# q, k and v formed two steps ahead of the scores, with the first steps reordered

### What does this kernel compute?

```python
mod = (_silu(c) @ wmod).reshape(16, 6, 1, -1)
sa, ca, ga, sb, cb, gb = (mod[:, i] for i in range(6))
ga, gb = (sign(g) * max(abs(g), 0.25) for g in (ga, gb))
h = layernorm(x) * (1 + ca) + sa
x = x + ga * attention(h)        # 16 heads of 8, whole sequence of 256, q/k/v/out projections
h = layernorm(x) * (1 + cb) + sb
x = x + gb * ffn(h)

def ffn(x):
    xn = layernorm(x) * ln_g + ln_b
    abel = gelu(xn @ aw1 + ab1) @ aw2 + ab2
    moe = sum over 6 experts of w_e * (gelu(xn @ ew1[e] + eb1[e]) @ ew2[e] + eb2[e])   # top 2
    nonabel = moe @ expm(gens[0]) @ expm(gens[1]) @ expm(gens[2]) @ expm(gens[3])
    gate = sigmoid(concat(abel, nonabel) @ gc_w + gc_b)
    return x + abel * (1 - gate) + nonabel * gate
```

### What does the change do?

In step b, q, k and v are now those of entry b+2 and the normalised x is that of entry b+3, and step -4 is gone. On GpSimd the split of q and k now stands behind the normalisation and ahead of the split of the row maxima. On SyncE the eight DMAs of a stack now stand ahead of the two of the first half of the maxima. In the first steps the modulation is cut in two, the columns early and the rows late; the generators' scaling moves a step earlier; the series takes its ten terms in steps -2 and -1 where it had steps -1 and 0; ScalarE clears the v blocks and one stack, which GpSimd and VectorE had done; loads are reordered and the feed-forward weights load in two parts; and TensorE runs matmuls of ones by ones (`keep_busy`) into a bank nothing reads then. In the last block VectorE forms the difference that GpSimd had formed.

```diff
@@ iterations: every engine's order of steps
-            step(-4, -4, 0)
             step(-3, -3, 1)
             step(-2, -2, 2)
             between()
-        SERIES_AT = [(-1, n) for n in (4, 7, 10, 13)] + [(0, n) for n in (0, 2, 4, 6, 8, 10)]
+        SERIES_AT = [(-2, n) for n in (8, 10, 12)] + [(-1, n) for n in (0, 2, 4, 6, 8, 10, 12)]
@@ SyncE, step
+                if 0 <= f + 2 < BATCH:
+                    need(sp, split_ok, b + 3)
+                    if f <= 1:
+                        sp.wait_ge(stack_init[(u + 2) % BUFS], 2)
+                    stack_dma((u + 2) % BUFS)
                 if 0 <= f + 1 < BATCH:
                     max_dma(b + 1, (u + 1) % BUFS, 0)
-                if 0 <= f + 3 < BATCH:
-                    need(sp, split_ok, b + 4)
-                    if f <= 0:
-                        sp.wait_ge(stack_init[(u + 3) % BUFS], 2)
-                    stack_dma((u + 3) % BUFS)
+                if f == -2:
+                    sp.dma_start(w_ffn[:, CHUNKS * P:], a["w_ffn"][:, CHUNKS * P:]).then_inc(w_ffn_in, 16)
...
+                if f == -1:
+                    sp.dma_start(x_keep[:, 8:TILES, :], a["x"][8:TILES].rearrange("t p e -> p t e")).then_inc(x_in[2], 16)
+                if f == 0:
+                    sp.dma_start(w1, a["w_ffn"][:, 0:CHUNKS * P]).then_inc(w1_in, 16)
@@ GpSimd, step
+                if 0 <= f + 3 < BATCH:
+                    b3 = b + 3
+                    pool.wait_ge(stat_ok, b3 + 1)
...
+                    if f > -2:
+                        pool.tensor_tensor(xhat[:], x_keep[...], mv[...], ALU.subtract).then_inc(xsub_ok, 1)
+                        pool.wait_ge(xsub_ok, b3 - 1)
+                        pool.tensor_tensor(xhat[:], xhat[:], rstd[...], ALU.mult).then_inc(xhat_ok, 1)
+                if 0 <= f + 2 < BATCH:
+                    b2 = b + 2
+                    need(pool, qk_ok, b2 + 1)
+                    if f > -2:
+                        pool.wait_ge(stack_in[(u + 1) % BUFS], stacked(b + 1, (u + 1) % BUFS))
+                        settle(pool, p_settled)
+                        split_qk(pool, b2)
...
                 if 0 <= f + 1 < BATCH:
                     split_max(b + 1, (u + 1) % BUFS, 0)
-                if 0 <= f + 3 < BATCH:
-                    b3 = b + 3
-                    need(pool, qk_ok, b3 + 1)
-                    if f > -3:
-                        pool.wait_ge(stack_in[(u + 2) % BUFS], stacked(b + 2, (u + 2) % BUFS))
-                        settle(pool, p_settled)
-                        split_qk(pool, b3)
@@ ScalarE, ahead of the steps
+            fill(v_blocks[:].rearrange("p a t h w -> p (a t h w)"), 0.0).then_inc(v_blocks_clear, 1)
...
@@ TensorE
+            def keep_busy(n):
+                for _ in range(n):
+                    pe.matmul(smax_bank[0][:, 0:P], ones[:], ones[:], start=True, stop=True)
+            pe.wait_ge(const_ok, 2)
+            keep_busy(7)
...
                     if n == SLOT["x_turn"] and pre:
-                        pe.wait_ge(xhat_ok, b3 + 1)
-                        if f == -3:
-                            pe.wait_ge(mod_ok, 3)
-                            pe.wait_ge(bo_sum_ok, 1)
-                        need(pe, qk_ok, b3)
+                        if f == -2:
+                            keep_busy(7)
+                        pe.wait_ge(xhat_ok, b2 + 1)
+                        if f == -2:
+                            pe.wait_ge(c_t_ok, 1)
+                        need(pe, qk_ok, b2)
...
+                    if (f, n) == (-2, 2):
+                        keep_busy(6)
+                        modulation_cols()
+                        pe.wait_ge(gen_abs_ok, 1)
+                        pe.matmul(pv_bank[0][:], ones[:], gen_abs[:]..., start=True, stop=True).then_inc(gen_sums_done, 1)
...
+                    if f == -2 and n in (8, 10, 12):
+                        keep_busy(3)
@@ VectorE, last block
+                        if f == BLOCKS:
+                            dve.tensor_tensor(diff[:], acc[:, 1 - p], abel[:, 1 - p], ALU.subtract).then_inc(diff1, 1)
```

More of the change, by code:

```diff
@@ L114, in build @@
         mod_dram = nc.dram_tensor("mod_dram", (BATCH, 5, EMB), F32).ap()
-        x_keep = sb("x_keep", [P, TILES + TPB, EMB])
+        x_keep = sb("x_keep", [P, TILES, EMB])
         ident = sb("ident", [P, P])
@@ L247, in build @@
             sem(n) for n in ("c_in", "w_attn_in", "vec_in", "bcast_in", "gen_in", "w_ffn_in"))
-        eb2_in = sem("eb2_in")
+        eb2_in, w1_in = sem("eb2_in"), sem("w1_in")
         const_ok, ffn_const, diag_steps, parts_zero, v_blocks_clear = (
@@ L261, in build @@
             sem(n) for n in ("series_ok", "rot_turned_sq", "rot_t_sq_ok", "square_done", "square_steps", "rot_ok"))
-        bn_ok, stat_ok, var_ok, rstd_ok, xhat_ok, x_turned, x_pad, xsub_ok = (
-            sem(n) for n in ("bn_ok", "stat_ok", "var_ok", "rstd_ok", "xhat_ok", "x_turned", "x_pad", "xsub_ok"))
+        bn_ok, stat_ok, var_ok, rstd_ok, xhat_ok, x_turned, xsub_ok = (
+            sem(n) for n in ("bn_ok", "stat_ok", "var_ok", "rstd_ok", "xhat_ok", "x_turned", "xsub_ok"))
         h_ok, qk_done, qk_ok, qk_high_ok, split_ok, v_done = (
@@ L359, in _ @@
             sp.dma_start(vec_rows[:], a["vec_rows"]).then_inc(vec_in, 16)
+            sp.dma_start(w_attn[:].rearrange("p j e -> p (j e)"), a["w_attn"]).then_inc(w_attn_in, 16)
             sp.dma_start(gen[:], a["gens"].rearrange("g i j -> i g j")).then_inc(gen_in, 16)
-            sp.dma_start(w_attn[:].rearrange("p j e -> p (j e)"), a["w_attn"]).then_inc(w_attn_in, 16)
+            sp.dma_start(x_keep[:, 2:8, :], a["x"][2:8].rearrange("t p e -> p t e")).then_inc(x_in[1], 16)
             sp.dma_start(bcast[:], a["bcast"].to_broadcast([P, NB])).then_inc(bcast_in, 16)
[L363 to L368, removed]
             def max_dma(b, u, r):
@@ L384, in step @@
             def step(b, f, u):
+                if f == -1:
+                    sp.wait_ge(mod_rows_steps, 7)
+                    sp.dma_start(mod_dram, mod_rows[:]).then_inc(mod_rows_stored, 16)
                 if f == BATCH - 3:
@@ L438, in _ @@
             pool.wait_ge(const_ok, 4)
+            pool.memset(q_stack[:, 0].bitcast(F32), 0.0).then_inc(stack_init[0], 1)
             for g in range(NG):
@@ L487, in step @@
                     front(0, 0)
[L488 to L493, removed]
+                if 0 <= f + 3 < BATCH:
+                    b3 = b + 3
+                    pool.wait_ge(stat_ok, b3 + 1)
+                    need(pool, x_turned, b3)
@@ L500, in step @@
[L500 to L512, removed]
@@ L513, in step @@
-                if f == -3:
-                    pool.memset(k_stack[:, 3].bitcast(F32), 1.0).then_inc(stack_init[3], 1)
-                    pool.memset(q_stack[:, 3].bitcast(F32), 0.0).then_inc(stack_init[3], 1)
+                    pool.wait_ge(rstd_ok, b3 + 1)
+                    if f > -2:
+                        pool.tensor_tensor(xhat[:], x_keep[:, bass.ds(TPB * b3, TPB), :], mv[:, :, 0:1].to_broadcast([P, TPB, EMB]), ALU.subtract).then_inc(xsub_ok, 1)
+                        pool.wait_ge(xsub_ok, b3 - 1)
+                        pool.tensor_tensor(xhat[:], xhat[:], rstd[:].rearrange("p (t o) -> p t o", o=1).to_broadcast([P, TPB, EMB]), ALU.mult).then_inc(xhat_ok, 1)
@@ L520, in step @@
                     pool.tensor_scalar(gcb_half[:], gcb[:], 0.5, None, ALU.mult).then_inc(ffn_const, 1)
+                if f == -1:
+                    pool.memset(k_stack[:, 2].bitcast(F32), 1.0).then_inc(stack_init[2], 1)
+                    pool.memset(q_stack[:, 2].bitcast(F32), 0.0).then_inc(stack_init[2], 1)
                 if 0 <= f + 1 < BATCH:
                     split_max(b + 1, (u + 1) % BUFS, 0)
-                if 0 <= f + 3 < BATCH:
-                    b3 = b + 3
-                    need(pool, qk_ok, b3 + 1)
-                    if f > -3:
-                        pool.wait_ge(stack_in[(u + 2) % BUFS], stacked(b + 2, (u + 2) % BUFS))
-                        settle(pool, p_settled)
-                        split_qk(pool, b3)
+                if f == -1:
+                    pool.memset(k_stack[:, 3].bitcast(F32), 1.0).then_inc(stack_init[3], 1)
+                    pool.memset(q_stack[:, 3].bitcast(F32), 0.0).then_inc(stack_init[3], 1)
                 if f == BATCH - 3:
@@ L537, in step @@
                     pool.wait_ge(scores_t_done, 16 * (BATCH - 2))
+                    pool.wait_ge(w1_in, 16)
                     pool.tensor_copy(w1_parts[:, 0, :], w1).then_inc(w1_hi, 1)
@@ L565, in ffn @@
                     rstd_of(0, q + 1)
-                if 0 <= f - 1 < BLOCKS:
+                if 0 <= f - 1 < BLOCKS - 1:
                     pool.wait_ge(acc_ok, EXPERTS * q)
@@ L601, in _, with fill, fill_stack @@
             act.activation(c_t[:], mx[:, 0:BATCH], ACT.Identity).then_inc(c_t_ok, 1)
+            def fill(dst, value):
+                n = 1
+                for size in dst.shape[1:]:
+                    n = n * size
```

(165 more changed lines are left out.)

9 lines of the change are left out of this document (3 added, 6 removed).

### What did one profiled run look like?

How to read it: one execution, slowest core, us unless ns; L and a number is a source line. 1 busy time by engine, 2 the same in 40 slices (tenths; PEclk the granted TensorE clock), 3 DMA queues, 4 the chain that set the end, 5 groups by cost and what they waited for, 6 DMA issues and landing times.

```text
span 530.9 us, 13749 instructions
## 1 busy us (share of the span) xinstructions
PE 496.5 (94%) x4259; PEld 392.1 (74%) x4259; DVE 433.2 (82%) x1203; ACT 314.1 (59%) x647; POOL 216.3 (41%) x335
## 2 busy tenths in 40 slices
PE   2479999999999999999999989999999999999993
PEld 1357767667667676666656688999999999999992
DVE  6757788888888888888988369898989898989745
ACT  1122577777877777777775645555555555555441
POOL 7752453344344433344154033434343434344222
PEclk9969999999999999999998999999999999999998
DMA  7731133323223333322202000020101010101000
GB/s 226 250 104 43 51 93 83 93 63 82 67 80 91 91 91 85 87 76 67 83 15 63 0 1 1 8 43 2 51 0 49 0 49 0 49 0 30 1 22 20
DMA packets 33654, 30.66 MB, mean 58 GB/s; under 512 B 3223, under 2 KB 32452, under 8 KB 33492
## 3 DMA queue, kind: packets, MB, share of 16 engines
q1 hardware_dynamic: 33620, 30.23, 20.5%
HBM read 10.78 MB, written 2.14 MB: 24 GB/s over the span
## 4 chain that ended last, share of the span: by engine, by line
PE 89%; DVE 7%; DMA 1%; issue 1%; ACT 1%; POOL 0%; SPq 0%; DVEq 0%; POOLq 0%; ACTq 0%
PE smax L1061 17%; PE st L1035 16%; PE smax L869 16%; PE pv L779 11%; PE pv L1035 5%; PE mx L918 3%; PE pv L818 3%; PE pv L829 2%; PE my L926 2%; PE st L875 2%; DVE row_max L1295 2%; PE mx L801 1%; PE pv L812 1%; DMA w_attn<-in_w_attn 1%; PE my L787 1%
## 5 line engine op out<-in xcount | busy, mean ns | idle before, releaser
L1295 DVE TENSOR_REDUCE row_max<-smax 128x2 f32<-128x512 f32 x256 | 165.2, 684 | 29.1 <-PE smax L869 28.6
L652 ACT ACTIVATE prob<-st 128x512 f32<-128x512 f32 x256 | 140.2, 589 | 53.4 <-PE st L875 52.7
L723 ACT ACTIVATE prob<-smax,vec_cols 128x512 f32<-128x512 f32 x128 | 87.7, 685 | 93.2 <-PE smax L1061 92.0
L1061 PE MATMUL smax<-stacks 128*128 128x512 f32 x384 | 119.7, 420 | 0.0
L1035 PEld LDWEIGHTS st<-ew_rot,prob 128*128 128x128 f32 x768 | 99.9, 191 | 9.1 <-ACT prob L723 1.0
L869 PE MATMUL smax<-stacks 60*128 60x256 f32 x512 | 103.5, 314 | 2.8 <-DVE row_max L1295 2.1
L869 PEld LDWEIGHTS smax<-stacks 60*128 60x128 f32 x512 | 72.0, 187 | 43.1 <-DVE row_max L1295 21.3
L875 PE MATMUL st<-stacks 62*128 62x256 f32 x512 | 102.8, 314 | 0.8 <-ACT prob L652 0.8
L1035 PE MATMUL st<-ew_rot,prob 128*128 128x128 f32 x768 | 101.2, 275 | 0.0
L875 PEld LDWEIGHTS st<-stacks 62*128 62x128 f32 x512 | 71.4, 186 | 2.5 <-ACT prob L652 1.2
L779 PE MATMUL pv<-prob,v_blocks 128*32 128x256 f32 x1024 | 68.9, 386 | 0.0
(11 more groups left out here) (215 smaller groups left out, 783.5 us busy)
## 6 DMA issues: line engine op xcount, KB each, us to landing
stacks<-qk_parts SPq DMA_DIRECT2D x128, 128.0 KB, 2.4
w_ffn<-in_w_ffn SPq DMA_DIRECT2D x1, 2051.0 KB, 16.5
gate_b<-mod_dram SPq DMA_DIRECT2D x16, 128.0 KB, 3.0
mod_b<-mod_dram SPq DMA_DIRECT2D x16, 128.0 KB, 3.0
out<-prob SPq DMA_DIRECT2D x8, 256.0 KB, 2.4
stacks<-max_rows SPq DMA_DIRECT2D x64, 8.0 KB
mod_b<-mod_dram SPq DMA_DIRECT2D x16, 64.0 KB, 3.0
w_attn<-in_w_attn SPq DMA_DIRECT2D x1, 768.0 KB, 6.2
```

The source lines that it names most:

```text
L652: act.activation(prob[:, n % 8, :], st_bank[n % 2][:], ACT.Exp, scale=SCALE).then_inc(exp_done, 1)
L723: act.activation(hid[:, c % 4, :], smax_bank[c % 2][:], ACT.Gelu, bias=b1c[:, c:c + 1]).then_inc(gelu_ok, 1)
L1061: last = pe.matmul(smax_bank[c % 2][:], w1_parts[:, wi, P * c:P * (c + 1)], xn_parts[:, p, xi, :], start=i == 0, stop=i == 2)
L1295: dve.tensor_reduce(row_max[:, (u + 1) % 2, place(n, u + 1)[2], :], smax_bank[n % 2][:].rearrange("p (t k) -> p t k", t=TPB), AX_X, ALU.ma ...
```

### How long did it take before?

| | before |
|---|---|
| time, median of 3 runs | 533.98 us (533.92 to 534.11) |
| profiled execution | 532.6 us |
| its span in the profile | 530.9 us |
| TensorE busy | 496.5 us (94%) |
| VectorE busy | 433.2 us (82%) |
| ScalarE busy | 314.1 us (59%) |
| GpSimd busy | 216.3 us (41%) |
| chain that ended last | TensorE 89%, VectorE 7% |
| mean granted TensorE clock | 0.983 |

### What happened to the run time?

Slower: a run takes 4.3% more time than it did.

| | before | after |
|---|---|---|
| time, median | 534.05 us (533.92 to 544.62, 4 runs) | 557.75 us (554.79 to 561.62, 4 runs) |
| ratio after / before | | 1.043 (95% interval 1.037 to 1.049) |
| profiled execution | 532.6 us | 556.78 us |
| its span | 530.9 us | 554.9 us |
| TensorE busy | 496.5 us | 509.8 us |

The kernel became 4.3% slower (the medians alone give 1.044). The profile says where to look. This is the span in slices (TensorE's busy tenths and its clock), with the chain of work that ended last, then the group of score matmuls with the idle time ahead of them (columns: busy us, mean ns, idle us and what ended it).

The account below looks back on a forecast made before the run. The prediction took the attention steps to be bound by a chain of normalisation, split, DMA issues and landing; 534 us less 12 at the start plus 34 in fourteen steps gave about 555 us, with 8 chances in 10 for 540 to 563.

Parts of the forecast that it names:

- The attention steps lose about 2.4 us each: Attention steps: stacks are needed when the next step begins, not a whole step later; fourteen steps lose 34 us.
- The wait is 2.7 us, less 0.3 for VectorE's lead: Step's first scores: TensorE waits 2.7 us for both DMAs of the maxima; VectorE's lead afterwards may return 0.3 us.
- the landing of the maxima: End of the step's chain: if the maxima's DMAs land as fast as the stack's, the second arrives at about 104.4 us.
- The wait can't be worked off over the steps: Attention steps: normalisation needs statistics taken inside the step, so the wait of 2.7 us can't be worked off.
- The start gives 12 us: First steps: first entry's scores run in earnest about 10 us sooner, and a warmer TensorE gives some 2 us more.
- the 2 us that a faster clock was to give: Start of the kernel: a warmer TensorE, granted half its clock between 34 and 40 us before, gives some 2 us.
- The last block gives a few tenths: Last block of the kernel: gains a few tenths of a us at most.
- The sum, 534 - 12 + 34 = 555 us: Whole kernel: 534 us less 12 for the start plus 34 for the attention steps, about 555 us.
- The other side, 522 us if the split or the issues ended 3 us sooner: Attention steps: the wait vanishes under TensorE work and only the start counts, about 522 us; faster by over 0.2%: 0.13.

### Why was the prediction right, and which of its terms were off?

The kernel became slower because TensorE had to wait about 2.1 us at the start of almost every attention step, 27.5 us in all, for the end of a chain of GpSimd work and DMAs that the shallower pipeline no longer hides.

- **The attention steps lose about 2.4 us each** (right, and the main cause of the result). With q, k and v formed two steps ahead, a stack written in a step is read when the next begins. Normalisation, split, eight DMA issues of 0.64 us, the two DMAs of the maxima and their landing form a chain as long as the step and longer. Steps went from 14.89 to 17.32 us on average, 29.2 us over the twelve steps measured, and TensorE waited 27.5 us in 13 waits for the last of these DMAs. With the split moved ahead of the normalisation on GpSimd, and nothing else changed, the steps fell to 15.13 us and the kernel to 525.17 us. With four of the eight DMAs left out it took 524.96 us.
- **The wait is 2.7 us, less 0.3 for VectorE's lead** (the place is right, both sizes are off, and their sum is near by luck). The wait was 2.1 us on average. It was too long in the prediction by one term, the landing of the maxima: 2.4 to 2.5 us had been taken from the stack's DMAs of 128 KB, but the maxima's DMA of 8 KB landed 1.74 us after its issue began. With 0.7 us less the sum gives 2.0. VectorE's lead gave nothing back: steps whose clock stayed at 1.00 took 17.0 us, 2.1 more than before, as much as the wait. What raised the average to 2.43 us was a term that the prediction didn't have: behind 3 of the 13 waits TensorE ran at half its clock for some 3 us, at 119 to 121 us for one. The Trainium skill, page "DMA: Bandwidth & Descriptors", section "Anatomy of one DMA — SWDGE (gpsimd) path", gives about 2 us fixed cost for each DMA on the path through GpSimd. The DMAs here go through SyncE, and the 1.74 us of an 8 KB transfer is a little less.
- **The wait can't be worked off over the steps, because the normalisation hangs on statistics taken inside the step** (right). It recurred in 13 steps and did not shrink. The run with the maxima's DMAs issued ahead of the stack's sharpened this: its waits in the steps were 4.4 to 6.4 us, TensorE was at half its clock behind each, which started the chain later still, and the kernel took 621.74 us.
- **The start gives 12 us** (mis-sized for this kernel). At the transposes of the normalised x in step 1 (66.34 us after, 73.65 before) the changed kernel was 7.3 us ahead, with one wait of the new kind, 2.4 us, already behind it; without that wait it would have been 9.7. From 27 to 36 us its TensorE was granted half its clock, so the 2 us that a faster clock was to give did not come: the stretch was as long as before, where it lay from 32 to 41. With the split ahead of the normalisation, an execution without such a stretch was 14.2 us ahead at the same place (59.45 against 73.65).
- **The last block gives a few tenths** (mis-sized). From the end of the last matmul to the end of the span it was 530.9 - 521.9 = 9.0 us before and 554.9 - 547.2 = 7.7 after. Before, GpSimd formed the difference while VectorE formed the gate's products; VectorE alone was done with both sooner, and the products themselves were shorter, as the first point on the hardware below shows.
- **The sum, 534 - 12 + 34 = 555 us** (557.75 measured; added up exactly it is 556). Some of that closeness is luck, as the start gave less than forecast and the steps lost a little less too. The measured terms of the two profiled executions are +29.2 for twelve steps, -7.3 for the start and +2.1 for all the rest, in which one more such step, the projections that moved into step 13, a longer stretch of half clock after the attention steps (about 310 to 319 us, where the kernel before had 287 to 291) and the 1.3 us of the last block are mixed.
- **The other side, 522 us if the split or the issues ended 3 us sooner** (the condition did not hold in this kernel; where the chain was shortened, the time came within about 3 us): 525.17 us with the split moved ahead, where the issues began about 2.2 us sooner in the step, and 524.96 us with four DMAs left out, where they took 2.6 us less.

### What carries over to other kernels?

Before a pipeline is made one step shallower, write out the whole chain from the producer to the first reader in the next step, with the serial issue time of its DMAs (eight small ones were 5.1 us here, more than their landing), and compare it with the step. The DMA named at the end of a wait is only the last link: sending it first made this kernel 64 us slower, while moving 2 us of work ahead of 2.5 us of other work on an engine that was 37% busy made each step 2.2 us shorter and the kernel 33 us faster.

### What did the runs show of the hardware?

- **Small operations of VectorE took several times as long beside GpSimd's work.** In the last block before the change, VectorE formed four products of 128x128 while GpSimd formed the difference. Two of them took about 1340 ns, as long as one operation of GpSimd (1.37 us), and two about 285. After the change, with GpSimd idle, all four took 285 to 291 ns:

```profile
L1379 DVE CUSTOM_DVE_ANT_0 gen_t<-v_blocks,bcast x4: 281/817/1343, 523.1 to 524.8; 128x128 f32<-128x128 f32 x4
```

```profile
L1418 DVE CUSTOM_DVE_ANT_0 gen_t<-v_blocks,bcast x4: 285/286/291, 548.4 to 549.1; 128x128 f32<-128x128 f32 x4
```

  In the first microseconds a scaling of 128x16 elements took 3.03 us beside GpSimd's clearing of the v blocks, and 0.18 us when ScalarE did the clearing:

```profile
11.96 3.51 POOL L504 MEMSET v_blocks<- 128x4096 f32 x1
...
12.47 3.03 DVE L1128 TENSOR_SCALAR mod_t<-mod_t 128x16 f32<-128x16 f32 x1
```

```profile
11.16 0.18 DVE L1160 TENSOR_SCALAR mod_t<-mod_t 128x16 f32<-128x16 f32 x1
```

  The Trainium skill, page "SBUF — State Buffer", section "SBUF: two separate sides", describes a pair of ports that GpSimd and some operations of VectorE share under an exclusive lock held for a whole instruction. If the scaling takes that pair, it ends by this rule when the clearing does, and the trace agrees: both ended at 15.5 us. No run here changed this alone.
- **A wait of TensorE costs more than its length.** Half clock followed waits of 2.08, 2.39 and 2.90 us in the changed kernel, and each of the 15 waits of 4.4 to 6.4 us in the one with the maxima's DMAs ahead of the stack's. The mean granted clock was 0.917 in the latter, 0.969 in the changed kernel and 0.986 in the one almost without such waits. The Trainium skill, page "TensorE: Matmul & The Clock Gate", section "HAM oscillation — how this bites in real kernels", tells of waits for DMA that drop the clock again in each round; the trace agrees for the 15 longer waits. Ten of the changed kernel's thirteen waits, of 1.5 to 2.2 us, were not followed by a drop, though one of 2.08 us was.
- **The first stretch of half clock comes and goes.** It lay at 32 to 41 us before, at 27 to 36 after, at 26 to 40 with four DMAs left out, and was absent in the profiled execution of the kernel with the split ahead of the normalisation. The changed kernel and this last one differ only in an order on GpSimd, and they kept TensorE busy for 12.7 and 12.2 of the 15.2 us from 8.8 us on. What brings it on stays open.
